# A state-space block with its feed-forward in one kernel: another order of the work around the second norm, another prologue and another end

### What is the reference?

```python
xn = layernorm(x)
def block(x):                                   # _L0_attn_ref
    zxbcdt = rmsnorm(x, norm1_w) @ in_proj_w.T
    z, xBC, dt_raw = split(zxbcdt)              # 256, 256 + 32, 4
    xBC = silu(conv_b + causal_conv(xBC, 4 taps))
    u, Bm, Cm = split(xBC)                      # 256, 16, 16; Bm, Cm divided by (their norm + 1e-6)
    dt, A = softplus(dt_raw + dt_bias), exp(A_log)
    # scan over time, by head (4 of 64) and state (16):
    #   w  = (w - dt * A * ys + dt * B * u) / (1 + dt**2 * A)
    #   ys = ys + dt * w;  o = sum over states of ys * C
    out = (o + D * u) * silu(z)
    h = x + out @ out_proj_w.T
    hn = rmsnorm(h, norm2_w)
    return h + (silu(hn @ gate_w.T) * (hn @ up_w.T)) @ down_w.T     # 352 wide
g = silu(_L0_ffn_ref(xn))
result = x + block(xn) * g
```

### Which lines change?

- On DVE, the angles and their fractions are worked before the second sequence's skip and gate; the first half of the convolution, one product of the feed-forward and the next pair's normalisation come before the convolution's second half.
- On PE, the first half of z is projected into W2 where the second half of u was; the second half of u follows into W1 after the second gate tile. All gate tiles go to W0 and all up tiles to W2. The second half of z is taken in two pieces, in X and W1.
- On ACT, the squares of h come after the sines, and the SiLU passes follow PE's new order.
- The epsilon of the second norm is a 129th column of h, so that the sum of squares holds it and POOL only takes the power; a guard against zero sums is the bias of a logarithm on ACT, where it was a pass of DVE.
- The first stage has code of its own, with the second pair's normalisation and transposes earlier; in the last stage, POOL works its products before the down projection, and DVE ends each half with a multiplication and an addition.

The core of the diff:

```diff
+            nc.gpsimd.memset(hx[:, :, P:], float(np.sqrt(P * 1e-6))).then_inc(pool_set, 1)
...
-                TT(hst[:, 1, js], hst[:, 0, js], eps[:, 2, js], ALU.add).then_inc(h_eps, 1)
-                pool.wait_ge(h_eps, 2 * k + b + 1)
-                TT(hst[:, 1, js], hst[:, 1, js], mhalf[:, js], ALU.pow).then_inc(h_rstd, 1)
...
+                TT(hst[:, 1, js], hst[:, 0, js], mhalf[:, js], ALU.pow).then_inc(h_rstd, 1)
...
             def stage(k, par):
                 n = k + 1
+                if not has_cur(k):
+                    norm_factors(k + 2)
...
@@ -383,6 +388,12 @@
                     reused(pool, out_done, SEM_DMA * BP * k)
                     for b in range(BP):
                         cc = slice(CB * b, CB * b + CB)
+                        if not has_next(k):
+
+                            TT(res[:, cc], g[:, cc], h[:, cc], ALU.mult).then_inc(sg_done, 1)
+                            pool.wait_ge(sg_done, 2 * k + b + 1)
+                            TT(res[:, cc], res[:, cc], xf[:, cc], ALU.add).then_inc(part_ready, 1)
+                            continue
                         pool.wait_ge(s_ready, 2 * k + b + 1)
                         TT(g[:, cc], g[:, cc], h[:, cc], ALU.mult).then_inc(sg_done, 1)
                         pool.wait_ge(sg_done, 2 * k + b + 1)
...
+            def first_stage():
+
+                front_tokens(0, W2)
+                front_bc(0, 0)
+                front_dt(0, 0)
+                project(W1, win[:, DI:DI + P], 0, u_mm)
+                project(W2, win[:, DI + P:2 * DI], 0, u_mm)
+                sum_squares(0)
+                quantised_to_features(0)
+                pe.wait_ge(later_in, LATER)
+                pe.wait_ge(scaled_later, 2)
+                decays_to_compact(0, W0)
+                pe.wait_ge(q_c, 1)
+                project(W0, win[:, 0:P], 0, z_mm)
+                pe.wait_ge(sz_ready, 1)
+                front_tokens(1, W0)
+                pe.wait_ge(xqT_ready, 1)
+                front_bc(1, 1)
+                pe.wait_ge(dt_ready, 1)
+                front_dt(1, 1)
+                for b in range(BP):
+                    z_last(0, 0, b, W0)
+                pe.wait_ge(u_ready, 2)
+                u_to_tokens(0, 0, 0, W1)
+                u_to_tokens(1, 0, 0, W2)
+                pe.wait_ge(bc_conv, 6)
+                pe.wait_ge(ke_ready, 1)
+                keys_to_tokens(0, 0)
+                pe.wait_ge(uT_ready, 1)
+                parts_in_place(0)
+                scores(0, 0, 0)
...
-                if cur:
-                    pe.wait_ge(gs_ready, NH * (2 * k + 2))
-                    decays_to_compact(n, W2)
-                    project(W1, win[:, DI:DI + P], nxt, u_mm)
-                    quantised_branch(k, par, 0)
-                    pe.wait_ge(yg_ready, 4 * k + 4)
-                    output_projection(k, par, 1)
-                    pe.wait_ge(q_c, n + 1)
-                    project(W2, win[:, DI + P:2 * DI], nxt, u_mm)
-                    for b in range(BP):
-                        if b == 0:
-                            pe.wait_ge(h_ready, 2 * k + 2)
-                        normalised_to_features(k, W0[:, SEQ * b:SEQ * b + SEQ], b)
-                    gate_up(k, W0, 0, 0)
-                    pe.wait_ge(u_conv, 6 * n + 3)
-                    gate_up(k, W1, 1, 0)
-                    pe.wait_ge(gsilu, 3 * k + 1)
-                    gate_up(k, W0, 1, 1)
-                    pe.wait_ge(u_conv, 6 * n + 6)
-                    gate_up(k, W2, 0, 1)
-                    quantised_branch(k, par, 1)
-                    pe.wait_ge(ff_ready, 3 * k + 1)
-                else:
-                    pe.wait_ge(later_in, LATER)
-                    pe.wait_ge(scaled_later, 2)
-                    decays_to_compact(n, W0)
-                    pe.wait_ge(u_conv, 6 * n + 6)
-                    project(W2, win[:, 0:P], nxt, z_mm)
+                pe.wait_ge(gs_ready, NH * (2 * k + 2))
+                decays_to_compact(n, W2)
+                project(W1, win[:, DI:DI + P], nxt, u_mm)
+                pe.wait_ge(yg_ready, 4 * k + 4)
+                output_projection(k, par, 1)
+                pe.wait_ge(q_c, n + 1)
+                project(W2, win[:, 0:P], nxt, z_mm)
+                pe.wait_ge(h_ready, 2 * k + 1)
+                quantised_branch(k, par, 0)
+                pe.wait_ge(h_ready, 2 * k + 2)
+                for b in range(BP):
+                    normalised_to_features(k, W0[:, SEQ * b:SEQ * b + SEQ], b)
+
+
+                gate_up(k, W0, 0, 0)
+                pe.wait_ge(sz_ready, 3 * n + 1)
+                gate_up(k, W2, 1, 0)
+                pe.wait_ge(gsilu, 3 * k + 1)
+                gate_up(k, W0, 0, 1)
+                pe.wait_ge(u_conv, 6 * n + 3)
+                project(W1, win[:, DI + P:2 * DI], nxt, u_mm)
+                pe.wait_ge(ff_ready, 3 * k + 1)
+                gate_up(k, W2, 1, 1)
+                quantised_branch(k, par, 1)
+                pe.wait_ge(gsilu, 3 * k + 2)
+                gate_up(k, W0, 0, 2)
+                pe.wait_ge(ff_ready, 3 * k + 2)
+                gate_up(k, W2, 1, 2)
+
+                pe.wait_ge(ke_ready, n + 1)
+                pe.wait_ge(g_scaled, NT * (k + 1))
+                keys_to_tokens(n, 0)
+                pe.wait_ge(state, 2 * k + 2)
+                z_last(n, nxt, 0, X)
                 pe.wait_ge(u_ready, 2 * n + 2)
                 u_to_tokens(0, n, nxt, W1)
-                if cur:
-                    pe.wait_ge(gsilu, 3 * k + 2)
-                    gate_up(k, W2, 0, 2)
-                    pe.wait_ge(ff_ready, 3 * k + 2)
-                    gate_up(k, W0, 1, 2)
-                    pe.wait_ge(uT_ready, 2 * n + 1)
-                else:
-                    pe.wait_ge(sz_ready, 2 * n + 1)
-                u_to_tokens(1, n, nxt, W1 if cur else W2)
-                if cur:
-                    pe.wait_ge(gsilu, 3 * k + 3)
-                    project(W2, win[:, 0:P], nxt, z_mm)
-                pe.wait_ge(ke_ready, n + 1)
-                if cur:
-                    pe.wait_ge(g_scaled, NT * (k + 1))
-                else:
-                    pe.wait_ge(xqT_ready, n + 1)
-                keys_to_tokens(n, 0)
-                pe.wait_ge(uT_ready, 2 * n + (2 if cur else 1))
-                z_last(n, nxt, 0)
+                pe.wait_ge(ff_ready, 3 * k + 3)
+                u_to_tokens(1, n, nxt, W2)
+                pe.wait_ge(uT_ready, 2 * n + 1)
+                z_last(n, nxt, 1, W1)
                 if has_norm(k):
-                    front(k + 2, par, lambda: z_last(n, nxt, 1))
-                else:
-                    z_last(n, nxt, 1)
-                pe.wait_ge(kc_in, LANES_IN * (n + 1))
-                pe.wait_ge(qd_ready, n + 1)
-                pe.wait_ge(qc_ready, 3 * (n + 1))
-                pe.wait_ge(sz_ready, 2 * n + 2)
-                if cur:
-                    pe.wait_ge(ff_ready, 3 * k + 3)
-                    down(k, 0)
+                    pe.wait_ge(uT_ready, 2 * n + 2)
+                    front_tokens(k + 2, W2)
+                    pe.wait_ge(keT_ready, 2 * n + 1)
+                    front_bc(k + 2, par)
+                    pe.wait_ge(sz_ready, 3 * n + 2)
+                    front_dt(k + 2, par)
+
+                parts_in_place(n)
+                pe.wait_ge(uT_ready, 2 * n + 2)
+                pe.wait_ge(sz_ready, 3 * n + 3)
+                pe.wait_ge(gsilu, 3 * k + 3)
+                down(k, 0)
                 scores(n, 0, 0)
-                if cur:
...
-                    A(hn[:, j, :], h[:, j, :], ACT.Square, accum_out=hst[:, 0, j:j + 1]).then_inc(h_sq, 1)
+                    A(hnx[:, j, :], hx[:, j, :], ACT.Square, accum_out=hst[:, 0, j:j + 1]).then_inc(h_sq, 1)
...
+                for i, (fn, arg) in enumerate(((ACT.Ln, {"bias": floor[:]}), (ACT.Exp, {"scale": 0.5}), (ACT.Ln, {"bias": tiny[:]}),
+                                               (ACT.Exp, {"scale": -1.0}))):
...
+            def silu_z_last(n, b, W):
+                act.wait_ge(z_mm, 3 * n + 2 + b)
+                A(sz[:, 1, SEQ * b:SEQ * b + SEQ], W, ACT.Silu).then_inc(sz_ready, 1)
...
+                act.preload_act_table_set("silu_and_others")
+                squares(k, 1)
+                last_tap(n, 0, nxt)
+                evacuate_hnT(k, W0[:, 0:SEQ], 0)
+                silu_z(n, W2)
+                evacuate_hnT(k, W0[:, SEQ:T], 1)
+                gate(0)
+                scale_quantised(k, par, 0)
+                gate(1)
+                silu_u(n, nxt, 0)
+                last_tap(n, 1, nxt)
+                scale_quantised(k, par, 1)
+                gate(2)
+                place_own_queries(n)
+                evacuate_keys(n, 0)
+                silu_z_last(n, 0, X[:])
+                silu_u(n, nxt, 1)
+                evacuate_u(n, 0, W1)
+                evacuate_u(n, 1, W2)
+                silu_z_last(n, 1, W1[:, SEQ:T])
                 if has_norm(k):
```

(245 more changed lines are left out.)

241 lines of the change are left out of this document (85 added, 156 removed).

### What did one profiled run look like?

One profiled execution on the slowest core, in us unless ns is written; L12 is line 12 of the kernel. 1 busy time (PEld: TensorE's weight loads), 2 busy tenths in 40 slices (PEclk: granted clock), 3 DMA queues, 4 the chain that ended last, 5 costly groups with the idle time before them and its releaser, 6 DMA issues.

```text
span 503.3 us, 12379 instructions
## 1 busy us (share of the span) xinstructions
PE 416.7 (83%) x4960; PEld 272.0 (54%) x4960; DVE 394.4 (78%) x659; ACT 304.8 (61%) x557; POOL 248.8 (49%) x236
## 2 busy tenths in 40 slices
PE   0814589699979998897997999699969998889795
PEld 0303366347744676346763587347734675458634
DVE  6789969887988899876698889897989688716522
ACT  2584655777575865685356865777576875660160
POOL 5065151554635486644617358554845462634126
PEclk9955959799988999799598999899998999799798
DMA  5103200310230130311103121310230031303001
GB/s 166 37 8 83 85 3 9 86 42 23 73 72 14 43 87 9 85 42 47 44 8 85 42 62 35 85 42 23 73 78 8 1 88 24 69 0 87 1 0 42
DMA packets 34117, 24.02 MB, mean 48 GB/s; under 512 B 4624, under 2 KB 29584, under 8 KB 34064
## 3 DMA queue, kind: packets, MB, share of 16 engines
q1 hardware_dynamic: 34064, 23.25, 17.8%
HBM read 9.87 MB, written 4.19 MB: 28 GB/s over the span
## 4 chain that ended last, share of the span: by engine, by line
PE 57%; ACT 20%; DVE 14%; issue 6%; POOL 2%; DMA 1%; POOLq 0%; ACTq 0%; DVEq 0%
PE W L537 20%; PE W L560 9%; PE W L470 6%; PE W L399 5%; PE W L498 4%; ACT u L784 3%; DVE u L1014 2%; PE W L452 2%; ACT L847 2%; ACT L871 2%; DVE xn L949 2%; PE W L428 2%; ACT hn L743 2%; ACT ekq L761 2%; DMA xa<-in_x 1%
## 5 line engine op out<-in xcount | busy, mean ns | idle before, releaser
L537 PE MATMUL W<-hnT,wgu 128*128 128x512 f32 (+1 forms) x192 | 101.8, 686 | 6.4 <-ACT hnT L747 6.1
L399 PE MATMUL W<-xrT,win 128*128 128x512 f32 x128 | 64.8, 622 | 11.7 <-DVE u L985 10.3
L537 PEld LDWEIGHTS W<-hnT,wgu 128*128 128x128 f32 (+1 forms) x192 | 39.0, 211 | 59.3 <-issue 38.1
L985 DVE SCALAR_TENSOR_TENSOR u<-W,col,u 128x1018 f32<-128x1018 f32 (+2 forms) x48 | 60.8, 1278 | 1.5
L996 DVE TENSOR_TENSOR gs<-W,row 128x1024 f32<-128x1024 f32 x32 | 39.0, 1219 | 20.2 <-PE W L470 20.2
L882 ACT ACTIVATE sg<-W 128x1024 f32<-128x1024 f32 (+1 forms) x24 | 24.6, 1023 | 42.4 <-PE W L537 42.0
L560 PEld LDWEIGHTS W<-wd,ff 128*128 128x128 f32 (+1 forms) x384 | 44.0, 191 | 8.7 <-issue 7.0
L560 PE MATMUL W<-wd,ff 128*128 128x128 f32 (+1 forms) x384 | 46.8, 278 | 1.4 <-ACT sz L813 1.3
L319 POOL TENSOR_TENSOR hst<-hst,eps 128x4 f32<-128x4 f32 x16 | 8.9, 555 | 74.4 <-ACT hn L743 74.4
L387 POOL TENSOR_TENSOR g<-g,h 128x512 f32<-128x512 f32 x16 | 20.4, 1276 | 46.3 <-DVE h L1038 46.3
L377 POOL TENSOR_TENSOR g<-g,row 128x1024 f32<-128x1024 f32 x8 | 18.9, 2361 | 46.2 <-ACT g L755 46.2
(11 more groups left out here) (146 smaller groups left out, 970.9 us busy)
## 6 DMA issues: line engine op xcount, KB each, us to landing
xa<-in_x SPq DMA_DIRECT2D x8, 512.0 KB, 3.5
kc<-kk SPq DMA_DIRECT2D x32, 128.0 KB, 2.4
qf<-qq SPq DMA_DIRECT2D x32, 128.0 KB, 2.4
xf<-in_x SPq DMA_DIRECT2D x8, 512.0 KB, 4.7
out<-res SPq DMA_DIRECT2D x16, 256.0 KB, 2.4
rt<-rx SPq DMA_DIRECT2D x32, 24.0 KB, 1.9
row<-in_rows SPq DMA_DIRECT2D x1, 384.0 KB, 4.2
wgu<-in_w_gu SPq DMA_DIRECT2D x1, 352.0 KB, 4.3
```

The lines of the kernel that those rows point to most:

```text
L399: return mm(W[:, SEQ * b:SEQ * b + SEQ], w, xrT[:, par, b, TAPS - 1:], start=True, stop=True)
L537: return mm(W[0:w, SEQ * b:SEQ * b + SEQ], wgu[:, which, P * f:P * f + w], hnT[:, SEQ * b:SEQ * b + SEQ], start=True, stop=True)
L985: V.scalar_tensor_tensor(uv, W[:].rearrange("p (b t) -> p b t", b=BP)[:, :, 0:SEQ - sh], c(C_CW + TAPS * c_ + i), uv, ALU.mult, ALU.add).t ...
```

### How long did it take before?

| what | before |
|---|---|
| median of 3 runs | 504.83 us |
| profiled execution: its time, its span | 505.43 us, 503.3 us |
| busy share of PE, DVE, ACT, POOL | 83%, 78%, 61%, 49% |
| chain that ended last: PE, ACT, DVE, issue, POOL, DMA | 57%, 20%, 14%, 6%, 2%, 1% |
| mean of one ACT pass over 128x1024 (SiLU of a gate tile) | 1.02 us |
| PE's down projections, first of a stage, of two stages in a row | start at 288.78 and 342.92 us |
| PE's first matmul that waited for the state terms of the first pair | 64.46 us |
| PE's last down projection of the first sequence of the last pair | ends at 494.46 us |

### What did the forecast say?

TensorE was taken to set a stage's length, 54.1 us. The sum 505 + 18 (seven stages) - 4 (both ends), with some waits overlapping, gave 517 us; predicted 516 us, range 490 to 524.

### Did it help?

Slower: a run takes 11.5% more time than it did.

The changed kernel takes 564.56 us (median of 4 runs, 558.01 to 566.74) against 505.73 us for the kernel before on the same chip: a ratio of 1.1152, with a 95% interval of 1.1067 to 1.1237. The profiled execution took 564.69 us, with a span of 562.9 us.

What follows compares the result with a forecast made beforehand.

Steps and rivals of the forecast that it cites:

- Slower, because u's second projection comes too late: In each stage, u's second half, projected after the second gate tile, adds some 2.6 us; chance of over 1% slower 0.52.
- 2.6 us of waits behind it: Behind the last up tile: SiLU of u, its transposes, evacuations and the next pair's transposes follow one another, 2.6 us.
- What the last up tile waits for: tap, convolution, product: Before the last up tile: 1.15, 3.87 and 1.21 us, together 6.2 us, partly covered by TensorE's work; about 2 us wait.
- About 2 us gained in the norm of each stage: At the norm, TensorE's 2.9 us wait for the second half of hn shortens; first gate tile about 2 us earlier.
- About 2 us each at the prologue and the end: Prologue partly fills a 3.64 us load with other work; POOL's last products leave the chain at the end: 4 us back.
- 505 + 18 - 4: Whole kernel: time before, plus seven stages' growth of 18 us, minus 4 us at prologue and end.
- what is taken off for overlapping waits: In the total: some waits were taken to overlap, bringing the sum to 517 us; no separate size given.

### Why the direction was right and the size wrong

The main cause of the 59 us is one move that the forecast passed over: DVE's 8 passes that normalise a later pair stand, after the change, ahead of the convolution's second half, where POOL works one product after another. In one stage (from 322.59 us) they took 10.95 us, against 2.31 + 1.11 us in the kernel before; the last up tile of the feed-forward waited 10.6 us behind them, where it waits 3.0 us in the one stage that has no such passes, and then took 3.71 us in place of some 1.9 us, at a granted clock of 0.52. With those passes alone put behind the second product of the feed-forward, the kernel took 524.16 us instead of 564.56. With the order kept and POOL's query products and passes over g cut to an eighth, the passes took 2.13 us and the kernel 521.5 us. From the first gate tile to the end of the last up tile the seven stages take 161.9 us in the changed kernel and 118.5 us in that one: these 43.4 us match the whole difference between their times (43.1 us). With those passes alone put between the halves of the convolution in the kernel before, it took 550.18 us instead of 504.7.

Point by point:

- **Slower, because u's second projection comes too late.** Right as a mechanism, too low in size. The forecast had a wait of about 2 us at the last up tile and 2.6 us of waits behind it, and put the growth of a stage at 2.6 us. With POOL's products cut, which takes the collision away, the wait is 2.8 to 3.0 us, and the stages grow by 2.3 to 3.8 us. In one of them (57.75 us, 54.13 before) PE reaches the first gate tile 2.2 us earlier, then needs 17.20 us in place of 13.62 to the end of the last up tile, and 9.42 us in place of 7.17 from there to the next down projection. With u's second projection put one tile earlier as well, the kernel took 504.52 us, 17 us less, of which 14.7 us stand between the first gate tile and the end of the last up tile (14.78 us in most stages). So the place of u is the second, smaller cause, about 15 us. The 9.42 us behind the last up tile stayed, so what was added there does not come from that place; its cause was not tested.
- **What the last up tile waits for: tap, convolution, product.** This is the step that failed. The sum took DVE to be free when the tap is ready, and left out the block of 8 passes that the new order puts between the first product and the convolution. At its undisturbed price it would indeed have cost nothing: 2.13 us, in time in which DVE waits for the tap. But the passes beside POOL's products take POOL's time, 6.0 to 11.2 us in the six stages that have them. The trace of before held the warning: 8.67 us for 8 passes in the prologue, and a first half of 2.31 us beside a second of 1.11 us of the same 4 passes. The forecast did not ask why the same instruction had several durations.
- **About 2 us gained in the norm of each stage.** Right: from the first down projection to the next first gate tile PE took 33.34 us in one stage before and 31.43 after. The wait for the second half of the normalised h fell from 2.9 to 2.0 us, and that for its copy into features, 0.9 us before in one stage, is gone there: 1.8 us.
- **About 2 us each at the prologue and the end.** Right at the end: the tail behind the last down projection is 4.1 us in place of 6.2. At the start PE's first matmul behind the step sizes comes 2.8 us earlier (61.68 us, 64.46 before). At the first stage's first gate tile the lead is 8.0 us (86.38 us, 94.38 before), of which the norm gives 2; but how much the start is worth stays open, since the same prologues reached that tile at 90.97 us (old) and 90.15 us (new) in other runs.

The forecast of 516 us is thus close to what the change takes without most of the collision (521.5 and 524.16 us), in part by luck: the stages were put too short and the gain at the start too small. Its sum, 505 + 18 - 4, gives 519; what is taken off for overlapping waits comes from no row. The range, 490 to 524 us, had no room for the collision itself.

The Trainium skill has this rule on the page "SBUF — State Buffer", section "Who interferes with whom": VectorE in a 2-port mode, which `tensor_scalar` can enter, and GpSimd take a shared port pair as an exclusive lock for a whole instruction, and the one that comes second is fully blocked. The traces here agree: a pass takes 0.33 us at best and up to 2.50 us, the length of a 2.34 us pass of GpSimd and a little more, while GpSimd's passes keep their length. In the stage where the 8 passes took 10.95 us, seven of them end within 0.1 us behind the end of one of GpSimd's seven instructions. The convolution's passes, which read PSUM and SBUF, are not stretched beside the same work: three took 3.90 us with GpSimd idle (from 370.35 us) and 3.91 us beside two of its passes, in the run with the normalising put later. The traces show that VectorE's passes are held up and GpSimd's are not; that it is a port they do not show.

Not tried: a form of the normalising pass that would not meet POOL's work, and the passes on another engine. What each term costs in a single stage is read from the traces, not from a run of its own.

### What carries over to other kernels?

When an order changes, look at every instruction that now stands ahead of the one you follow, also the ones that nobody waits for, and at what the other engines do in that stretch: 8 passes that took 2.13 us in one place took 10.95 us beside GpSimd. A group whose mean is far above its shortest instruction (565 ns against 333 ns here) was here the sign of such a neighbour; look for one before moving the group. And when a repair brings a new wait of the same size as the one that it removed, as when u's projection was put one tile earlier (the last up tile's wait fell by 13.7 us, and the transposes of u waited 13.7 us), look first whether the same passes have met the same neighbour again.

### What did the runs show of the hardware?

- A long wait of TensorE can be paid twice. After 10.6 us without a matmul the next tile ran at a granted clock of 0.52 and took 3.71 us, and after the five other waits of 5.6 to 10.9 us in the changed kernel it took 3.60 to 3.73 us. After waits of 2.8 to 3.0 us it ran at 1.00 and took 1.96 us in eleven of 15 cases, in three kernels; the other four took 2.38 to 3.73 us, at 0.80 to 0.50. So at 3 us both happened.
- Where DVE's 8 short passes met POOL's run of products, DVE paid: its passes went from 2.13 us to 10.95 us, while POOL's pass over g took 2.34 us beside them and 2.36 us in the kernel before.
- The loss follows POOL's schedule and not DVE's work: 2.13, 3.47, 6.43, 7.28 and 10.95 us were measured for the same 8 passes, with POOL's work beside them cut, one pass over g, both passes over g, the query products, and the query products with both passes over g (one stage of each kernel).
